# In the first step, TensorE adds the natural block of every second chunk by a product with the identity

### What is the reference?

```python
def ref(x, W, U, w_scale):                 # x (8, 2048, 64), W = adj (8, 2048, 2048), U (2048, 16)
    Ws = 0.5 * (W + jnp.swapaxes(W, -1, -2))
    A = jax.nn.sigmoid(U @ U.T)
    K = Ws * A[None, :, :]
    deg = jnp.maximum(K.sum(axis=-1), 1e-12)
    d = jax.lax.rsqrt(deg)
    K = K * d[:, :, None] * d[:, None, :]
    return w_scale * jnp.einsum('bnm,bmc->bnc', K, x)
out = _layernorm(x + ref(x, adj, U, w_scale), axis=-1)
```

### What was edited?

In the first step alone, the odd chunk of each pair no longer gets a VectorE add. TensorE first writes the natural 128 x 512 block (narrower on diagonal units) into the PSUM place by two products with the 128 x 128 identity, one for each bank, and the transposes then accumulate onto it. The VectorE add of the even chunk counts for both. The line that raised a semaphore in `turn_pair` is only taken for steps held in a register, which this program has none of.

```diff
@@ add_mirror
+                by_tensor = not has(b, 1)
+                if by_tensor and c % 2 == 1:
+                    return
                 chunk = mirrored_chunk(parity, c)
-                dve.tensor_tensor(chunk, chunk, row_halves(w_blocks(m, k, col0 // P, KB)), ALU.add).then_inc(summed, 1)
+                dve.tensor_tensor(chunk, chunk, row_halves(w_blocks(m, k, col0 // P, KB)), ALU.add)\
+                    .then_inc(summed, 2 if by_tensor else 1)
@@ turn_pair
+                    onto_natural = c % 2 == 1 and not has(b, 1)
+                    if onto_natural:
+                        natural = LOAD_OF[I, J]
+                        pe.wait_ge(w_landed[natural % W_SLOTS][k // 2], 16 * (natural // W_SLOTS + 1))
+                        place, blocks = mirrored_chunk(parity, c), row_halves(w_blocks(natural, k, col0 // P, KB))
+                        for h in range(2):
+                            pe.matmul(place[:, h], ident[:, :], blocks[:, h], start=True, stop=False, skip_group_check=True)
                     for j in range(col0 // P, KB):
...
                         for h in range(2):
-                            last = pe.transpose(banks[:, h, at:at + H], w_ring[row_half(h), load % W_SLOTS, j, P * k:P * k + P],
-                                                ident[row_half(h), row_half(h)])
+                            block = w_ring[row_half(h), load % W_SLOTS, j, P * k:P * k + P]
+                            if onto_natural:
+                                last = pe.matmul(banks[:, h, at:at + H], block, ident[row_half(h), row_half(h)],
+                                                 is_transpose=True, start=False, stop=j == KB - 1, skip_group_check=True)
+                            else:
+                                last = pe.transpose(banks[:, h, at:at + H], block, ident[row_half(h), row_half(h)])
```

More of the change, by code:

```diff
@@ L1037, in turn_pair @@
                 what, n, step_before = ring_before("pair", m)
-                register = not isinstance(b, int)
                 waited = False
```

### Where does the old version spend its time?

How to read it: one execution, slowest core, us unless ns; L and a number is a source line. 1 busy time by engine, 2 the same in 40 slices (tenths; PEclk the granted TensorE clock), 3 DMA queues, 4 the chain that set the end, 5 groups by cost and what they waited for, 6 DMA issues and landing times.

```text
span 506.1 us, 14916 instructions
## 1 busy us (share of the span) xinstructions
PE 450.1 (89%) x5680; PEld 240.4 (48%) x5680; DVE 409.3 (81%) x772; ACT 344.4 (68%) x965; POOL 338.0 (67%) x323
## 2 busy tenths in 40 slices
PE   4788589999999998999899998989899898999992
PEld 2444334455445454555455544545454544555540
DVE  4699769689998899788989799879999798975433
ACT  3488848777678668677768767865877767885321
POOL 0378826785778857985878757884789667882100
PEclk9999999999999999999999999999999999999997
DMA  8889979999699987999799979998899979950020
GB/s 260 288 319 387 318 271 265 384 351 333 201 346 339 385 256 223 387 364 337 226 376 365 361 236 319 344 387 266 232 377 376 317 247 293 365 166 3 1 63 21
DMA packets 104983, 143.71 MB, mean 284 GB/s; under 512 B 39376, under 2 KB 39376, under 8 KB 104912
## 3 DMA queue, kind: packets, MB, share of 16 engines
q1 hardware_dynamic: 101120, 141.84, 82.1%
q10 hardware_dynamic: 3792, 0.92, 0.8%
HBM read 138.54 MB, written 4.19 MB: 282 GB/s over the span
## 4 chain that ended last, share of the span: by engine, by line
PE 30%; DMA 15%; ACT 3%; DVE 2%; issue 2%; SPq 1%; ACTq 0%; DVEq 0%
PE y L1141 14%; DMA w_ring<-in_adj_dram 11%; PE y L1155 6%; PE mirror L1060 5%; DMA out_dram<-res 4%; PE turned L1114 4%; SPq L566 1%; PE mirror L1133 1%; ACT back L903 1%; ACT summed_row L877 1%; ACT y_t L909 1%; DVE x_scaled L720 0%; PE turned L1133 0%; DVE s_store L692 0%; DVE mirror L676 0%
## 5 line engine op out<-in xcount | busy, mean ns | idle before, releaser
L645 POOL TENSOR_TENSOR colacc<-colacc,s_store 128x512 f32<-128x512 f32 (+2 forms) x232 | 265.4, 1144 | 57.0 <-DVE s_store L692 28.3
L676 DVE TENSOR_TENSOR mirror<-mirror,w_ring 128x512 f32<-128x512 f32 (+1 forms) x320 | 180.9, 611 | 43.7 <-DMA w_ring<-in_adj_dram 21.8
L1141 PE MATMUL y<-s_store,x_scaled 128*64 128x512 f32 (+3 forms) x640 | 200.1, 545 | 4.1 <-DVE x_scaled L720 4.0
L692 DVE TENSOR_TENSOR s_store<-mirror,a_store 128x512 f32<-128x512 f32 (+1 forms) x320 | 179.2, 602 | 14.4 <-PE y L1141 13.0
L903 ACT ACTIVATE back<-turned 128x512 f32<-128x512 f32 x210 | 116.8, 595 | 89.1 <-PE turned L1114 51.5
L877 ACT ACTIVATE summed_row<-s_store 128x512 uint8<-128x512 f32 (+1 forms) x320 | 177.0, 565 | 0.0
L1155 PE MATMUL y<-back,x_scaled 128*64 128x512 f32 (+3 forms) x504 | 161.6, 532 | 0.0
L1060 PEld LDWEIGHTS mirror<-ident,w_ring 64*128 64x128 f32 x2176 | 89.5, 149 | 122.5 <-issue 66.4
L1060 PE MATMUL mirror<-ident,w_ring 64*128 64x64 f32 x2176 | 113.5, 242 | 18.7 <-DMA w_ring<-in_adj_dram 11.2
L1114 PE MATMUL turned<-ident,s_store 64*128 64x64 f32 x1680 | 73.3, 226 | 12.4 <-ACT back L903 12.4
L1141 PEld LDWEIGHTS y<-s_store,x_scaled 128*64 128x64 f32 x640 | 53.8, 137 | 61.2 <-issue 47.6
(11 more groups left out here) (73 smaller groups left out, 212.3 us busy)
## 6 DMA issues: line engine op xcount, KB each, us to landing
w_ring<-in_adj_dram SPq DMA_DIRECT2D x256, 512.0 KB, 7.3
x_in<-in_x_dram SPq DMA_DIRECT2D x8, 512.0 KB, 7.2
out_dram<-res SPq DMA_DIRECT2D x6, 512.0 KB, 7.3
out_dram<-res ACTq DMA_DIRECT2D x1, 512.0 KB, 3.9
out_dram<-w_ring ACTq DMA_DIRECT2D x3, 128.0 KB, 2.6
res<-in_L_gnn_U_dram SPq DMA_DIRECT2D x1, 128.0 KB, 4.0
out_dram<-w_ring SPq DMA_DIRECT2D x1, 128.0 KB, 2.3
w_col<-in_L_gnn_w_scale_dram ACTq DMA_DIRECT2D x1, 0.5 KB, 3.4
```

The costliest lines, as they stand in the source:

```text
L645: pool.tensor_tensor(acc, acc, chunk, ALU.add).then_inc(cols_added, 1)
L676: dve.tensor_tensor(chunk, chunk, row_halves(w_blocks(m, k, col0 // P, KB)), ALU.add).then_inc(summed, 1)
L692: dve.tensor_tensor(row_halves(s_store[:, at:at + width]), mirrored_chunk(parity, c), row_halves(a_store[:, a0:a0 + width]), ALU.mult).the ...
L1141: pe.matmul(y[lane(J), J % 2, P * block0:SB], x_scaled[:, KB * I + k, :], s_store[:, at:at + SB - P * block0], start=first[J] == ("natural ...
```

### What were the times without the change?

| | before |
|---|---|
| median of three runs | 511.06 us (510.42 to 517.71) |
| profiled execution, its own time | 507.88 us |
| its span | 506.1 us |
| TensorE busy | 450.1 us (89%) |
| VectorE busy | 409.3 us (81%) |
| ScalarE busy | 344.4 us (68%) |
| GpSimd busy | 338.0 us (67%) |
| TensorE records of the transposes in `turn_pair` | 2176, mean 242 ns |
| VectorE adds of `add_mirror` | 320, 180.9 us |

### Faster or slower?

The edit cost 1.9% of the run time.

| | before | with the change |
|---|---|---|
| median | 510.74 us (6 runs, 507.28 to 517.71) | 519.50 us (6 runs, 517.74 to 521.63) |
| ratio | | 1.0187, 95% interval 1.0138 to 1.0235 |
| profiled execution, its own time | 507.88 us | 519.13 us |
| its span | 506.1 us | 517.3 us |
| TensorE busy | 450.1 us | 466.8 us |

What follows compares the result with a forecast made beforehand. In the first step the loads were taken to pace off-diagonal units and TensorE the opening diagonal units; from the second step TensorE is the limit. 4 + 3 - 2.5 = 4.5 us later: 516 us, range 507 to 530.

Steps and rivals of the forecast that it cites:

- The term for the diagonal units: Three diagonal units before 25 us: 2.2 us more TensorE work each, less 0.85 us of VectorE, gives 4 us later.
- The credit of 2.5 us for VectorE between 25 and 35 us: About four pairs at 25 to 35 us, where VectorE set the pace: fewer adds save some 2.5 us.
- The off-diagonal units: First step: a few slow pairs cost 3 us, then denser TensorE work brings the fast rate, below the loads' 5.42 us.
- The rival of the prediction: TensorE slow all first step: six units lose 3.4 us each, plus 4, 533 us; slower by over 2% had chance 0.32.

### Why was the prediction right about the way and short in size?

**The main cause.** The kernel became slower because TensorE is the engine that the other engines wait for while the first three diagonal units are made, and each product with the identity lengthens its work there one for one, at the slower of its two rates (1.65 us for 384 columns, 1.11 us for 128; a 512-column product takes 2.07 us at this rate and 1.13 us at the fast one). With products in those units alone the first VectorE add of an off-diagonal unit came 7.5 us later (32.52 against 25.02 us), and TensorE's first product for the column sums, which closes the step, 7.5 us later too; the whole change delayed them by 9.5 and 12.2 us. With the 384-column products alone the first off-diagonal add came 4.97 us later, for three times 1.65 us; with the 128-column products alone 2.07 us later, where two of the three were not hidden in a wait. VectorE's adds reach this chain where TensorE waits for a multiply by A: before, it stood 2.31 us for one at 17.75 us. With the odd adds left out, and no product put in, that wait fell to 2.04 us, and the first off-diagonal add came only 0.2 us earlier. The loads starve meanwhile: with the whole change DMA moved 3.2 MB from 15 to 35 us, against 5.6 MB. Behind that the off-diagonal units run at the pace of the loads (in the kernel before 387 GB/s at 45 to 50 us), so nothing is won back in the step. In the profile of the changed kernel the later steps keep 11.2 us of the lag to the end.

**Direction and range.** I forecast 516 us, slower by about 5 us, with a range of 507 to 530. The measured 519.5 us lies in it; 8.8 us were lost between the medians. The range was wide, and part of the agreement is luck: in the profiled first step, of which the forecast's terms speak, the loss was 12.2 us, where they gave 4.5 us.

**The term for the diagonal units** was mis-sized: 4 us forecast, 7.5 us measured with the products in those units alone. Two things in it were wrong. I priced the natural blocks of a unit by their 512 columns, at 2.2 us; they take 2.76 us (1.65 and 1.11 us), because a 128-column product still loads its 128-column weights in each of its four records, and these loads fill 0.93 us of its 1.11 us. And I took 0.85 us of VectorE's work off for each unit. With the products made and all VectorE adds kept, both the first off-diagonal add and the column sums lay 0.2 us behind the changed kernel: the adds were beside the path. The Trainium skill says, in "TensorE: Matmul & The Clock Gate", section "LDWEIGHTS (loading the stationary operand)", that a weight load costs by its columns and not by its contraction rows. For the products the trace nearly agrees: at the slow rate a load of 16 rows by 128 columns took 305 ns, one of 128 by 128 took 333 ns. The loads of the transposes, 64 rows by 128 columns, took 214 ns, so columns alone do not give the time of every load.

**The credit of 2.5 us for VectorE between 25 and 35 us** failed. VectorE was busy 9.87 of 10 us there, but with its odd adds left out, and no product put in, the column sums came 0.4 us earlier and the kernel ran at 1.0017 of before (0.9983 to 1.0051). VectorE then waited up to 2.07 us for the loads: where it had been full, the loads were the next limit right behind it.

**The off-diagonal units: 3 us forecast, 3.2 us measured** at the column sums, with products everywhere but in the first three diagonal units. The size is near, the mechanism was only half right, so that agreement is partly luck. TensorE did turn fast, after one 512-column product at 2.07 us and a second at 1.75 us. But there was a wait that the forecast had not: the natural block now passes through TensorE before VectorE may start, so a block that landed at 44.0 us reached VectorE at 45.6 us. The lag grew to 5.5 us there and shrank to 3.2 us at the step's end, where the products of the last diagonal unit took 0.92 and 0.66 us, the fast rate. What part of the 3.2 us the new wait makes is not shown: when the product read a block that had already landed, the column sums came no earlier (66.47 against 65.98 us), but TensorE fell back to its slow rate in that run. The remaining 1.5 of the 12.2 us arise only with both parts, behind the first off-diagonal add. In the changed kernel TensorE fell back to the slow rate at 47 and 63 us (a 512-column product took 2.07 and 2.08 us). I did not isolate that, and the cause of the 1.5 us stays open.

**The rival of the prediction**, TensorE slow for the whole step and 533 us (which counts the credit of 2.5 us in), did not happen: 512-column products took 1.13 us from 38 us on, but for the two at 47 and 63 us. The Trainium skill, in "TensorE: Matmul & The Clock Gate", section "Part 4: PE-mode transpose", holds that the full clock does not come on for transposes, as they do not count as busy the way products do. The traces fit that without proving it: before the change TensorE, with transposes and 16-row logit products, was busy 7.4 to 8.6 us in every 10 from 5 to 55 us and stayed slow, and with the identity products added it became fast at about 35 us; what the logit products count for no run separates.

**A fall of the recorded clock as the main cause** is ruled out. The granted clock read 0.83 to 0.89 at 45 to 75 us with the change, but 1.00 with products in the first three diagonal units alone, where most of the loss is found. With each of those products made twice it read 0.50 from 45 to 75 us and the column sums came at 70.34 us, against 70.33 us with each made once.

### What carries over to other kernels?

Moving work from a busy engine to another is priced stage by stage: what does the receiving engine do in the stage where each piece lands, and at which of its rates? A fully busy engine gains nothing from relief when the loads stand right behind it; leaving the work out altogether is a cheap test of that before anything is built in its place. And time lost ahead of a stage that the loads pace is not won back in that stage; here 11.2 of 12.2 us were still missing at the end. Later steps can add differences of their own: with the 128-column products alone another 4.3 us went in the second step.

### What did the runs show of the hardware that was not expected?

- With each product of the first three diagonal units made twice, the first off-diagonal add came at the same 32.52 us: TensorE reached its fast rate by 14.5 us, and what the added products took the other work gave back.
- In the changed kernel the granted clock reads 1.00 both at the slow rate before 35 us (512-column product 2.07 us) and at the fast one at 38 us (1.13 us). Only later falls are recorded, down to 0.50, the 1.2 GHz level, and there the same product takes 2.07 us again. Ahead of the first recorded fall the durations tell the level, not the clock column.
- TensorE fell back to the slow rate after short waits: where the product read a block already landed, TensorE stood 1.35 us for VectorE and 0.90 us for a load at 39 to 42 us, and the next product took 2.07 us. After a single wait of 1.23 us at 37 us, with products everywhere but in the first three diagonal units, it stayed fast (1.13 us).
- A product of 128 columns costs two thirds of one of 384 (1.11 and 1.65 us), for it loads its weights as often (0.93 us of loads in its 1.11 us).
